# A second feed-forward whose norm, turning and router run inside the attention stream ahead of it

**Trace summary.** The page is one execution under the profiler, slowest core; times in us unless marked ns, Lnnn a source line. Parts: engine busy times, 40 slices in busy tenths (PEclk is TensorE's granted clock), DMA queues, the critical chain, the costliest instruction groups (busy, mean ns, idle before and its releaser), DMA issues.

```text
span 1864.5 us, 31457 instructions
## 1 busy us (share of the span) xinstructions
PE 1604.8 (86%) x10409; PEld 1231.3 (66%) x10409; DVE 970.5 (52%) x3149; ACT 695.0 (37%) x1671; POOL 561.5 (30%) x782
## 2 busy tenths in 40 slices
PE   2798999999726999959999999999995688885999
PEld 1566666565424666648889899899884455544888
DVE  3588889888441000136544435444443488865444
ACT  2455554555311211213334334343341356553322
POOL 4466565565251110121012011120101356552000
PEclk9799999999857999979999999999996799995999
DMA  5334342223111332340000000000002222210000
GB/s 142 87 111 115 88 112 71 69 65 111 39 67 41 128 102 100 121 144 1 1 1 1 2 1 1 2 1 1 1 1 63 73 68 68 69 36 0 12 17 17
DMA packets 140167, 100.16 MB, mean 54 GB/s; under 512 B 21862, under 2 KB 133539, under 8 KB 139760
## 3 DMA queue, kind: packets, MB, share of 16 engines
q1 hardware_dynamic: 132736, 89.94, 17.0%
q0 software_dynamic: 3072, 7.45, 1.1%
q10 hardware_dynamic: 4208, 0.86, 0.3%
HBM read 42.11 MB, written 18.91 MB: 33 GB/s over the span
## 4 chain that ended last, share of the span: by engine, by line
PE 69%; DVE 10%; issue 7%; ACT 4%; POOL 3%; SPq 3%; DMA 2%; ACTq 1%; DVEq 0%; POOLq 0%
PE bank L1122 6%; PE bank L1134 6%; PE bank L1472 4%; PE bank L594 4%; PE bank L1774 3%; PE bank L1784 3%; PE bank L1535 3%; PE bank L696 3%; PE bank L1567 3%; PE bank L636 3%; PE bank L715 2%; SPq L537 2%; PE bank L1510 2%; DVE inverse L444 2%; PE bank L653 2%
## 5 line engine op out<-in xcount | busy, mean ns | idle before, releaser
L510 POOL TENSOR_TENSOR psums<-arena 128x256 f32<-128x256 f32 x384 | 283.5, 746 | 266.2 <-ACT arena L835 260.2
L835 ACT ACTIVATE arena<-bank 128x512 f32<-128x512 f32 (+1 forms) x384 | 211.7, 562 | 282.4 <-PE bank L653 254.4
L1424 POOL TENSOR_TENSOR arena<-arena,ones 128x256 f32<-128x256 f32 x64 | 46.5, 727 | 461.5 <-ACT arena L1657 461.4
L636 PE MATMUL bank<-arena 96*128 96x256 bf16 (+1 forms) x768 | 145.0, 272 | 42.8 <-DMA arena<-q_part 24.3
L653 PE MATMUL bank<-arena 98*128 98x256 bf16 (+1 forms) x768 | 141.4, 265 | 0.9 <-ACT arena L835 0.5
L636 PEld LDWEIGHTS bank<-arena 96*128 96x128 bf16 x768 | 56.2, 99 | 119.0 <-issue 28.9
L1472 PE MATMUL bank<-ctxs,arena 128*128 128x256 f32 (+1 forms) x512 | 120.6, 360 | 0.0
L1122 PE MATMUL bank<-oT,arena 128*128 128x512 f32 x256 | 113.8, 603 | 1.0 <-ACT oT L1152 1.0
L1134 PE MATMUL bank<-arena 128*128 128x256 f32 x512 | 112.6, 380 | 0.7 <-ACT arena L1159 0.7
L426 DVE CUSTOM_DVE_ANT_0 masked<-bank,kmask 128x256 bf16<-128x256 f32 x256 | 95.6, 418 | 26.9 <-PE bank L636 26.4
L1134 PEld LDWEIGHTS bank<-arena 128*128 128x128 f32 x512 | 96.6, 190 | 15.0 <-ACT arena L1159 1.5
(11 more groups left out here) (322 smaller groups left out, 3554.2 us busy)
## 6 DMA issues: line engine op xcount, KB each, us to landing
arena<-k_part SPq DMA_DIRECT2D x288, 64.0 KB, 2.4
arena<-q_part SPq DMA_DIRECT2D x288, 64.0 KB, 2.4
arena<-in_L_ffn_w SPq DMA_DIRECT2D x16, 1024.0 KB, 8.0
xe_rows<-arena SPq DMA_DIRECT2D x16, 257.0 KB, 3.6
arena<-xe_rows SPq DMA_DIRECT2D x16, 257.0 KB, 8.7
out_rows<-arena SPq DMA_DIRECT2D x16, 256.0 KB, 3.3
ctxs<-in_ctx SPq DMA_DIRECT2D x16, 256.0 KB, 3.4
X<-in_x SPq DMA_DIRECT2D x1, 2048.0 KB, 9.9
```

What stands on the lines that cost most here:

```text
L510: nc.gpsimd.tensor_tensor(psums[:, i % 8, :], probsT[:, i % 8, 0, :], probsT[:, i % 8, 1, :], ALU.add).then_inc(s_ps, 1)
L636: last = nc.tensor.matmul(bank[i % 2][:, j * cols:(j + 1) * cols], qS[0:STACK, g % 2, head_of(i), j * P:(j + 1) * P], kS[0:STACK, g % 2, h ...
L835: nc.scalar.activation(to, frm, ACT.Exp).then_inc(s_ex, 1)
```

**Timings so far.**

- Time before, median of 3: 1864.15 us (1862.57 to 1867.26)
- Profiled execution: 1866.19 us, its span 1864.5 us
- PE busy in the span: 1604.8 us (86%)
- DVE busy: 970.5 us (52%)
- ACT, POOL busy: 695.0 us (37%), 561.5 us (30%)
- PE's share of the chain that ended last: 69%
- Mean granted clock of PE: 0.933

**Computes.**

```python
x = x + _L1_xattn_ref(ctx_1024, ctx_1024, _layernorm(x, axis=-1), ...)   # 16 heads
x = x + _L1_ffn_ref(_layernorm(x, axis=-1), ...)

shared = jax.nn.silu(X @ sW1 + sb1) @ sW2 + sb2
logits = jnp.einsum('btd,ed->bte', X, routing_W) + expert_bias
activation = jnp.sqrt(jax.nn.softplus(logits))
top_vals, top_idx = jax.lax.top_k(activation, K)
combine = jnp.sum(jax.nn.one_hot(top_idx, E, dtype=X.dtype) * top_vals[..., None], axis=-2)
hdn = jax.nn.silu(jnp.einsum('nd,edh->enh', Xf, rW1) + rb1[:, None, :])
y = jnp.einsum('enh,ehd->end', hdn, rW2) + rb2[:, None, :]
routed = jnp.einsum('ne,end->nd', cf, y).reshape(B, T, d)
return shared + routed
```

**Modification.** Norm, turning and router of sequences 0 to 5 are put into the slots of the third stream, two sequences at a time (`FRONT`), with the norm's rows on GpSimd instead of VectorE; the root of the variance comes in three groups (sequences 0-3, 4-5, 6-7). The expert weights are worked out in two parts: sequences 0 to 5 in slots 116 to 127, sequences 6 and 7 among the experts of sequence 1. The square root and the absolute value, before on ScalarE, are now VectorE operations (an integer seed and three Newton steps; a maximum of x and -x). The experts of sequence 0 start in slot 128, after the last scores, between the last attended heads. The weight loads go out one per sequence of the stream. The weights are turned per sequence, and PE's expert loop is written out. The core of the diff:

```diff
         STREAM = {0: 2 * B, 2: B}
-        GROUPS = ((0, B // 2), (B // 2, B))
+        GROUPS = ((0, B // 2), (B // 2, B), (0, 4), (4, 6), (6, 8))
+        ROOTS = {0: (0, 1), 2: (2, 3, 4)}
+        LAST = B * 2 + B - 1
...
+        FRONT = (79, 95, 111)
+        ROUTED = ((0, TJ * 6), (TJ * 6, NT))
+        ROUTE_PARTS = 8
+        EXPS = 2
+        def normalise_rows(pool, b):
+            pool.wait_ge(s_gr, NROOT * (3 if b < 4 else 4 if b < 6 else 5))
+            wait_past(pool, f_xT, b - 1)
+            for j in range(TJ):
+                nc.gpsimd.tensor_scalar(xf[b % 2][:, j, :], X[:, b * TJ + j, :], mv[:, b * TJ + j, 0:1],
+                                        rstd[:, b * TJ + j:b * TJ + j + 1], ALU.subtract, ALU.mult).then_inc(f_xn, 1)
+        def add_expert_bias(pool, b):
+            pool.wait_ge(f_xn, TJ * (b + 1))
+            nc.gpsimd.tensor_tensor(X[:, b * TJ:(b + 1) * TJ, :], X[:, b * TJ:(b + 1) * TJ, :],
+                                    f_sb2[:].unsqueeze(1).broadcast_to([P, TJ, D]), ALU.add).then_inc(f_xb, 1)
+        def row_transposes(pe, b, to):
+            pe.wait_ge(f_xn, TJ * (b + 1))
+            for m in range(DH):
+                for j in range(TJ):
+                    last = nc.tensor.transpose(to[:, m * S + j * P:m * S + (j + 1) * P], xf[b % 2][:, j, m * P:(m + 1) * P], ident[:])
+            last.then_inc(f_xT, 1)
+        def keep_rows_transposed(act, b, frm):
+            act.wait_ge(f_xT, b + 1)
+            nc.scalar.copy(xT_all[:, :, b * S:(b + 1) * S], frm[:].rearrange("p (k s) -> p k s", k=DH)).then_inc(s_fk, 1)
+        def router_logits(pe, p):
+            pe.wait_ge(s_fk, 2 * p + 2)
+            for i in range(2):
+                for j in range(TJ):
+                    lo = (2 * p + i) * S + j * P
+                    for k in range(DH):
+                        last = nc.tensor.matmul(bank[7][:, (TJ * i + j) * E:(TJ * i + j + 1) * E], xT_all[:, k, lo:lo + P], f_router[:, k, :],
+                                                start=k == 0, stop=k == DH - 1)
+            last.then_inc(s_lg, 1)
+        def copy_logits(dve, p):
+            dve.wait_ge(s_lg, B + p + 1)
+            nc.vector.tensor_copy(logits[:, 2 * TJ * p:2 * TJ * (p + 1), :],
+                                  bank[7][:, 0:2 * TJ * E].rearrange("p (j e) -> p j e", e=E)).then_inc(s_lgc, 1)
+        def centred_logits(dve, u):
+            lo, hi = ROUTED[u]
+            dve.wait_ge(s_lgc, B + 3 + u)
+            step(dve, nc.vector.tensor_tensor(logits[:, lo:hi], logits[:, lo:hi], f_ebias[:].unsqueeze(1).broadcast_to([P, hi - lo, E]), ALU.add))
+            nc.vector.scalar_tensor_tensor(expv[:, lo:hi], logits[:, lo:hi], -1.0, logits[:, lo:hi], ALU.mult, ALU.max).then_inc(f_rt, 1)
...
+        def expert_weights(dve, u, part):
+            lo, hi = ROUTED[u]
...
-                for u in range(len(GROUPS)):
-                    done_at = GROUPS[u][1] - 1
+                for u in ROOTS[first]:
+                    done_at = B * first + GROUPS[u][1] - 1
                     if due(first, s, 24) == done_at:
-                        moments(1, u)
+                        moments((1, None, 5)[first], u)
                     for part in range(3):
                         if due(first, s, 25 + part) == done_at:
                             group_root(u, part)
+                if first:
+                    for p in range(3):
+                        if s == FRONT[p] + 4:
+                            copy_logits(dve, p)
+                    if s == 116:
+                        centred_logits(dve, 0)
+                    if s == 118:
+                        one_more(dve, 0)
+                    for part in range(ROUTE_PARTS):
+                        if s == 120 + part:
+                            expert_weights(dve, 0, part)
+                    for e, at_ in enumerate((133, 135, 137, 138, 140, 141, 142)):
+                        if s == at_:
+                            if e == 0:
+                                dve.wait_ge(f_xb, 1)
+                            accumulate(dve, 0, e)
...
+                if first:
+                    for p in range(4):
+                        for i in range(2):
+                            if s == (76, 90, 107, 140)[p] + 2 * i:
+                                normalise_rows(pool, 2 * p + i)
+                            if s == (82, 96, 113, 144)[p] + 2 * i:
+                                add_expert_bias(pool, 2 * p + i)
...
+                if (g := due(first, s, -9)) is not None and g >= 2 * B:
+                    ffn_load(sp, g - 2 * B)
...
+                if g >= LAST - 1:
+                    pe.wait_ge(s_lgc, B + g - LAST + 2)
...
+                    if g >= LAST - 2:
+                        pe.wait_ge(s_fk, 2 * (g - LAST + 3))
...
+                    if g == LAST:
+                        pe.wait_ge(s_lgc, B + 3)
...
+                if first:
+                    for p in range(3):
+                        if s == FRONT[p]:
+                            pe.wait_ge(s_kc, DH * (min((s + 19) // H, B - 1) + 2 * B + 1))
+                            row_transposes(pe, 2 * p, bank[6])
+                        if s == FRONT[p] + 2:
+                            pe.wait_ge(s_fk, 2 * p + 1)
+                            row_transposes(pe, 2 * p + 1, bank[6])
+                        if s == FRONT[p] + 4:
+                            pe.wait_ge(s_shc, HEADS * (2 * B + s // H) + 2)
+                            router_logits(pe, p)
+                    if s == 128:
+                        pe.wait_ge(s_fw, 16 * 7)
+                        pe.wait_ge(s_mx, H * (LAST + 1))
+                        hidden(pe, 0, 0)
+                    if s == 129:
+                        hidden(pe, 0, 1)
+                    if s == 130:
+                        pe.wait_ge(s_ex, H * (LAST + 1))
+                        hidden(pe, 0, 2)
+                    if s == 131:
+                        expert_outputs(pe, 0, 0)
+                    if s == 132:
+                        hidden(pe, 0, 3)
+                        pe.wait_ge(s_on, 2 * LAST + 1)
+                        expert_outputs(pe, 0, 1)
+                    if s >= 134 and s < 138:
+                        hidden(pe, 0, s - 130)
+                        expert_outputs(pe, 0, s - 132)
                 for r in range(HEADS):
...
+                if first:
+                    for p in range(3):
+                        for i in range(2):
+                            if s == FRONT[p] + 2 * i + 1:
+                                keep_rows_transposed(act, 2 * p + i, bank[6])
+                    if s == 117:
+                        exp_of_logits(act, 0)
+                    if s == 119:
+                        log_of_sum(act, 0)
+                    if 128 <= s < 136:
+                        silu(act, 0, s - 128)
...
+        def ffn_dve(dve):
+            copy_logits(dve, 3)
+            centred_logits(dve, 1)
+            accumulate(dve, 0, 7)
+            one_more(dve, 1)
+            accumulate(dve, 0, 8)
+            dve.wait_ge(f_xb, 2)
+            for e in range(E + 1):
+                accumulate(dve, 1, e)
+                if e < ROUTE_PARTS // 2:
+                    expert_weights(dve, 1, 2 * e)
+                    expert_weights(dve, 1, 2 * e + 1)
+            with dve.Fori(2, B) as b:
+                dve.wait_ge(f_xb, at(b, 1, 1))
                 for e in range(E + 1):
-                    hidden(b, e)
+                    accumulate(dve, b, e)
+        def turn_weights_of(pe, b):
+            wait_past(pe, s_cfs, at(b, 1, 0))
+            for j in range(TJ):
+                last = nc.tensor.transpose(bank[6][0:E, j * P:(j + 1) * P], cf[:, b * TJ + j, :], ident[:])
+            last.then_inc(s_cft, 1)
+        def keep_weights(act, b):
+            act.wait_ge(s_cft, at(b, 1, 1))
+            wait_past(act, f_y, at(b, E + 1, 0))
+            nc.scalar.copy(cfs[0:E, :], bank[6][0:E, 0:S]).then_inc(s_cfs, 1)
+        def ffn_pe(pe):
+            pe.wait_ge(s_shc, HEADS * (LAST + 1))
+            row_transposes(pe, 6, bank[7])
+            pe.wait_ge(s_res, B * 5)
+            row_transposes(pe, 7, bank[6])
+            hidden(pe, 0, E)
+            expert_outputs(pe, 0, E - 2)
+            router_logits(pe, 3)
+            pe.wait_ge(f_cf, 1)
+            turn_weights_of(pe, 0)
+            expert_outputs(pe, 0, E - 1)
+            for b in range(1, B):
+                for e in range(E + 1):
+                    hidden(pe, b, e)
                     if e:
+                        expert_outputs(pe, b, e - 1)
+                    else:
+                        expert_outputs(pe, b - 1, E)
+                    if e == 6:
+                        pe.wait_ge(f_cf, 2)
+                        turn_weights_of(pe, b)
+            expert_outputs(pe, B - 1, E)
+        def ffn_act(act):
+            keep_rows_transposed(act, 6, bank[7])
+            keep_rows_transposed(act, 7, bank[6])
+            silu(act, 0, E)
```

(172 more changed lines are left out.)

16 lines of the change are left out of this document (removed).

**Forecast.** TensorE was taken as busiest in the third stream (44 of 50 us), VectorE behind it at 41. 1864 - 39 behind the stream + 4 in it = 1829 us, 1814 to 1845 us in 8 of 10 cases.

**After the run.** Change in run time: -0.29%.

The changed kernel takes 1858.24 us (median of 20, 1853.45 to 1867.96); the kernel before took 1863.42 us beside it (median of 20, 1860.87 to 1868.82). The ratio is 0.9971, with a 95% interval of 0.9960 to 0.9982: faster by about 0.3%, where 1.9% were forecast. The profiled execution after spans 1855.8 us, the one before 1864.5 us.

What follows compares the result with a forecast made beforehand.

Steps and rivals of the forecast that it cites:

- 39 us less behind the stream: After the last sequence's residual: 138 instead of 177.5 us remain, since six sequences' front and some first-sequence expert work move earlier.
- 4 us more in it: Third stream: about 10 us of added TensorE router and turning work, less 6 us given back by starting earlier.
- What remains behind the last residual: From the last sequence's residual to the kernel's end: 138 instead of 177.5 us, minus 39.
- The rest of the first sequence: After the last residual: root, rows and turning of sequences 6 and 7, plus the first sequence's remaining expert work, 16 us.
- the seven other sequences: Experts at the kernel's end: 116 us, with about 6 us for weight turns and waits on the late router half.
- The added work on TensorE: Third stream: router and turning add about 1.7 us at full clock per sequence, 10 us for six.
- The stream grows by the router's and turning's own time, 10 us, and by nothing else: Third stream: six sequences' added TensorE work makes 10 us, little fitting into its 6 idle us in 50.
- The earlier start: Start of the third stream: seven weight loads no longer go out before the context load, giving back 6 us.
- The clock as the danger: Experts after the stream: a wait drops TensorE to half speed for half of seven sequences, 58 us, 1887 us; little weight.

**Why the prediction was wrong.**

The forecast was 1829 us: 39 us less behind the stream, 4 us more in it. Measured were 1858.24 us. The main cause: the stream that takes in the new work ended 29.1 us later, not 4, and nearly ate the 37.8 us won behind it. It did so more through waits than through work. TensorE waits for a copy that stands behind other work in ScalarE's program, and the last projection waits for reciprocals that stand behind the expert weights in VectorE's. The stream is 2.7 us ahead of the kernel before when the first rows are turned; the three intervals with the turning and router grew by 24.1 us, the last one by 7.6 us. TensorE's added work is 9.7 us of this. With ScalarE's copy of the turned rows put first in its slot, and nothing else changed, the three intervals took 10.2 us less and the kernel 1848.89 us; with the expert weights of six sequences and their logarithm left out as well, the last interval was about as long as before (17.5 us) and the kernel took 1843.05 us.

- **What remains behind the last residual: right.** Forecast was 39 us less, from the rows of the norm, turning and router that ran there before; the profiled runs show 182.2 us before and 144.5 us after, 37.8 us less. The rest of the first sequence took 19 us for a forecast of 16, the seven other sequences 122 us for 122.
- **The added work on TensorE: right in itself.** About 10 us were forecast for three pairs of sequences. A pair's turning and router took 0.66, 0.63 and 1.95 us, 3.2 us. With the copy put first, the two full intervals that hold such work were 3.9 and 3.4 us longer than before.
- **The stream grows by the router's and turning's own time, 10 us, and by nothing else: the step that failed.** The forecast asked how much of the work fits into TensorE's idle time, and not whom TensorE has to wait for inside it. Two turnings share one PSUM bank, so the second waits until ScalarE has copied the first, and ScalarE had an exponential, a cast, a copy of shift rows and its DMA issue ahead of that. TensorE idled 2.5, 2.3 and 1.8 us, and its granted clock over the three intervals was 0.90, 0.89 and 0.78, where it was 1.00, 1.00 and 0.94 before. The copy's place alone gave back 10.2 us in them: TensorE idled 3.9 us less and was busy 6.3 us less with the same number of matmuls. That these 6.3 us are the clock is read from the windows (1.00, 0.94 and 0.82 with the copy first), not from a run of its own. They are no fixed price either: with the copy put one slot later two waits of 2.8 and 2.3 us were followed by a clock of 1.00.
- **The expert weights on VectorE: not in the sum at all.** Six sequences' weights were put into the slots after the last row maxima, where VectorE had been busy for 5.8 of 17 us. But the last two reciprocals of the attention stand behind them in VectorE's program, and the last projection waits for those. This interval grew from 17.0 to 24.6 us (26.3 us with the copy first); with the weights and their logarithm left out besides, it was 17.5 us, with the first sequence's experts in it, which the forecast had put there at no price. Leaving out the logarithm's table loads alone gave nothing (1858.88 us): the wait only moved from ScalarE to VectorE.
- **The earlier start: mis-sized.** Forecast were 6 us from loads that no longer stand ahead of the first context rows; the first projection came 1.4 us earlier and the first residual 2.5 us, 0.3 us of both won ahead of the stream. Beside the load stood the norm, whose 16-element operation took 4.99 us on VectorE while GpSimd filled a tile, in both kernels. Before, the turned rows were ready at 1444.2 us and the turned context at 1446.2 us, so the chain that named the load had only 2 us to give.
- **The clock as the danger: the right fear in the wrong place.** It was named for the experts behind the seam, at 58 us. There it was 0.80 for 16.3 us and then 0.99 to 1.00. It came in the stream, for some us behind waits.

The Trainium skill's page "TensorE: Matmul & The Clock Gate", section "HAM oscillation — how this bites in real kernels", says that TensorE, when it waits between its bursts, can fall back to the lower clock and start the next burst in it. The trace agrees in this: right behind the 2.51 us wait the granted clock was 0.50, and 16 matmuls took 1.93 us that took 1.07 us without it. The waits in that section's example are longer than this one, and here not every wait was followed by the lower clock, as said above.

What stays open: the interval of sequence 6 is 6.6 us longer than before even with the copy first, of which 3.2 us are work. The waits there are for VectorE's row maxima (2.9 us, 0.5 us before), between which the new root stands, and the clock is 0.82; no run separated them.

**What to carry to other kernels.**

Before work is moved into a stream on a queue that runs in order, follow each new piece to the next piece of the old work behind it: the price is its busy time, and on top of that the waits inside the piece and the clock that they may cost. A free stretch on an engine is only free if nothing that the end waits for stands behind it in that engine's program. When a row on the chain is taken away, look for the second-last arrival at the same place; it bounds the gain.

**What the hardware showed that was not expected.**

GpSimd held VectorE up far more than their busy shares say. A VectorE operation on 16 elements a partition took 4.99 us under a 6.92 us fill on GpSimd (0.17 us for the same operation behind the stream before) and ended with the fill. One on 8 elements took 5.94 us beside GpSimd instructions that followed each other without a gap, and ended with the last of them. Three of 0.96 us took 1.90 us each beside additions on GpSimd. The Trainium skill's page "SBUF — State Buffer", section "SBUF: two separate sides", says that these two engines share a pair of ports: an instruction of GpSimd, or one of VectorE in a mode with two ports (or with two inputs in SBUF, against a GpSimd instruction that reads SBUF), whichever starts first, holds the pair until it is done, while the other engine stands still. The trace agrees for the operation under the fill; in the 5.94 us case the wait went over eight instructions of GpSimd and not one.
